# A two-layer graph network: the first batches' work in another order on four engines

### What is the reference?

```python
def _L0_gnn_ref(X, A, W, a, bias_a, bias_W):
    XW = jnp.einsum('bnf,fo->bno', X, W)
    s_j = jnp.einsum('bnf,f->bn', XW, a[0, :f])
    s_i = jnp.einsum('bnf,f->bn', XW, a[0, f:])
    Z1 = s_i[:, :, None] + s_j[:, None, :] + bias_a[None, None, :]
    den = jnp.exp(Z1)
    num = jnp.einsum('bik,bkj->bij', A, den)
    nz = num != 0
    att = jnp.where(nz, den / jnp.where(nz, num, 1.0), 0.0)
    buf = jnp.einsum('bij,bjf->bif', att, XW)
    return jnp.einsum('bij,bjf->bif', A, buf) + bias_W

def _L1_gnn_ref(clip, adj_mat, W, bias, prelu_a):
    clip_fc = jnp.einsum('bnf,of->bno', clip, W)
    graph_o = jnp.einsum('bnm,bmo->bno', adj_mat, clip_fc) + bias
    return jnp.where(graph_o >= 0, graph_o, prelu_a[0] * graph_o)

h = jnp.maximum(_layernorm(x), 0.0)
x = x + _L0_gnn_ref(h, adj, ...)
h = jnp.maximum(_layernorm(x), 0.0)
x = x + _L1_gnn_ref(h, adj, ...)
```

### Which lines change?

It changes only the order in which four engines issue the same instructions. On VectorE dots(0,1) and w(0) come before stats1(1), and dots(1,1) with w(1) after x1(0). On TensorE column_sums(0) goes in after three chunks of R(0), turn_sum(0) after R(0), and the chunks of R(1), column_sums(1), turn_sum(1) and the product of batch 0 are interleaved in another way. On ScalarE relu_centred(1) comes after keep_turned(0), column_exponentials(1) after normalise(0,1), relu_centred(2) before keep_turned(1), and relu_centred(4) before keep_turned(3). On GpSimd add_bias, set_up_bias, e_parts and the variances change places.

```diff
@@ -308,26 +308,26 @@
             variance1(1)
             add_bias(0, 1)
             e_parts(1)
-            pool.wait_ge(g_ready, 1)
             add_bias(1, 0)
-            add_bias(1, 1)
+            root2(0, 0)
             set_up_bias()
-            root2(0, 0)
             root2(0, 1)
             lower_part(0, 0)
+            add_bias(1, 1)
             variance1(2)
             lower_part(0, 1)
-            e_parts(2)
+            pool.wait_ge(g_ready, 2)
             add_bias(2, 0)
             add_bias(2, 1)
+            e_parts(2)
+            variance1(3)
             variance2(1)
-            variance1(3)
+            add_bias(3, 0)
+            add_bias(3, 1)
             lower_part(1, 0)
             lower_part(1, 1)
             e_parts(3)
             variance2(2)
-            add_bias(3, 0)
-            add_bias(3, 1)
             for t in range(3, B):
                 at(variance1, t + 1)
                 pool.wait_ge(g_ready, t + 1)
@@ -483,22 +483,22 @@
             dve.wait_ge(wa_done, 1)
             dots(0, 0)
             row_exponents(0)
-            stats1(1)
             dots(0, 1)
             column_exponents(0)
             column_weights(0)
+            stats1(1)
+            g_parts(0)
             dots(1, 0)
             row_exponents(1)
-            g_parts(0)
-            dots(1, 1)
-            column_exponents(1)
             add_attention(0, 0)
             stats2(0, 0)
             moments2(0, 0)
-            column_weights(1)
             add_attention(0, 1)
             stats2(0, 1)
             moments2(0, 1)
+            dots(1, 1)
+            column_exponents(1)
+            column_weights(1)
             stats1(2)
             stats1(3)
 
@@ -639,19 +639,19 @@
             act.wait_ge(rows_done, 1)
             run(rows_sb[:], GT[:, 0, 0:2 * F + 1], ACT.Copy).then_inc(rows_ready, 1)
             row_exponentials(0)
-            relu_centred(1)
             column_exponentials(0)
             copy_sum(0)
             keep_turned(0)
+            relu_centred(1)
             row_exponentials(1)
-            column_exponentials(1)
             normalise(0, 0)
             upper_part(0, 0)
+            normalise(0, 1)
+            column_exponentials(1)
+            upper_part(0, 1)
             copy_sum(1)
-            normalise(0, 1)
-            upper_part(0, 1)
+            relu_centred(2)
             keep_turned(1)
-            relu_centred(2)
             set_up_bias()
             row_exponentials(2)
             relu_centred(3)
@@ -672,11 +672,8 @@
             copy_product(1, 1)
             copy_sum(3)
             for t in range(3, B):
-                if t == 3:
-                    keep_turned(t)
                 at(relu_centred, t + 1)
-                if t > 3:
-                    keep_turned(t)
+                keep_turned(t)
                 normalise(t - 1, 0)
                 upper_part(t - 1, 0)
                 normalise(t - 1, 1)
@@ -817,28 +814,28 @@
 
             set_up()
             pe.wait_ge(pick_ready, P // 32)
-            row_sums(0, range(0, 2))
+            row_sums(0, range(0, 3))
             column_sums(0)
+            row_sums(0, range(3, CHUNKS))
             turn_sum(0)
-            row_sums(0, range(2, CHUNKS))
             spread_projection(0)
             weighted(0)
 
-            row_sums(1, range(0, 1))
-            row_sums(1, range(1, 2))
+            row_sums(1, range(0, 2))
+            product(0, 0, range(0, HT), (0,))
             row_sums(1, range(2, 3))
+            product(0, 1, range(0, HT), (0,))
             column_sums(1)
-            for h in range(2):
-                product(0, h, range(0, HT), (0,))
-            turn_sum(1)
             product(0, 0, range(0, HT), (1,))
             row_sums(1, range(3, CHUNKS))
             product(0, 1, range(0, HT), (1,))
+            turn_sum(1)
+            product(0, 0, range(HT, T), (0,))
             spread_projection(1)
             weighted(1)
-            for part in range(2):
-                for h in range(2):
-                    product(0, h, range(HT, T), (part,))
+            product(0, 1, range(HT, T), (0,))
+            for h in range(2):
+                product(0, h, range(HT, T), (1,))
 
             row_sums(2)
             pe.wait_ge(bias_ready, 3)
```

### What did one profiled run look like?

The page is one execution under the profiler, slowest core; times in us unless marked ns, Lnnn a source line. Parts: engine busy times, 40 slices in busy tenths (PEclk is TensorE's granted clock), DMA queues, the critical chain, the costliest instruction groups (busy, mean ns, idle before and its releaser), DMA issues.

```text
span 143.9 us, 4514 instructions
## 1 busy us (share of the span) xinstructions
PE 120.6 (84%) x1624; PEld 80.8 (56%) x1624; DVE 117.0 (81%) x623; ACT 81.7 (57%) x219; POOL 88.1 (61%) x165
## 2 busy tenths in 40 slices
PE   0602682499997999979999999999999999999990
PEld 0302572236676844974398448844984497437880
DVE  2569589994998999689998999899989936995454
ACT  4165300578946913597299429943993459297150
POOL 0169665595568769969888978787878604550000
PEclk9999999999999599999999999999999999999999
DMA  4999999999969961999299999995999331203313
GB/s 128 422 430 428 421 419 402 427 417 421 367 221 424 426 266 30 376 419 418 83 335 372 418 353 344 371 421 203 362 375 420 132 150 68 82 0 146 125 46 125
DMA packets 7511, 42.43 MB, mean 295 GB/s; under 512 B 833, under 2 KB 1346, under 8 KB 3394
## 3 DMA queue, kind: packets, MB, share of 16 engines
q1 hardware_dynamic: 6624, 39.32, 68.5%
q10 hardware_dynamic: 866, 2.82, 5.0%
HBM read 37.95 MB, written 4.19 MB: 293 GB/s over the span
## 4 chain that ended last, share of the span: by engine, by line
PE 66%; DVE 16%; ACT 11%; DMA 3%; issue 2%; POOL 1%; ACTq 0%; DVEq 0%
PE GT L779 36%; PE Y L814 7%; ACT r_sb L565 6%; PE R L736 6%; PE Q L747 6%; DVE prod_sb L376 4%; PE S L756 3%; DMA x_sb<-x 3%; DVE x_sb L425 2%; DVE st_sb L367 2%; ACT h_sb L589 2%; PE Y L811 2%; DVE st_sb L432 2%; PE S L766 2%; PE S L762 1%
## 5 line engine op out<-in xcount | busy, mean ns | idle before, releaser
L779 PE MATMUL GT<-adj_sb,hi_sb 128*128 128x512 bf16 x120 | 32.4, 404 | 2.3 <-ACT hi_sb L596 2.3
L779 PE MATMUL GT<-adj_sb,lo_sb 128*128 128x512 bf16 x120 | 30.9, 388 | 0.0
L589 ACT ACTIVATE h_sb<-x_sb,nb_sb,rs_sb 128x128 f32<-128x128 f32 x64 | 26.2, 481 | 7.1 <-POOL nb_sb L271 7.1
L376 DVE SCALAR_TENSOR_TENSOR prod_sb<-r_sb,WA 128x128 f32<-128x128 f32 x128 | 27.9, 282 | 2.2 <-ACT r_sb L565 2.2
L289 POOL TENSOR_TENSOR lo_sb<-h_sb,hi_sb 128x512 f16<-128x512 f32 x14 | 16.2, 1158 | 11.6 <-ACT hi_sb L596 11.1
L565 ACT ACTIVATE r_sb<-x_sb,nm_sb 128x128 f32<-128x128 f32 x64 | 19.6, 389 | 5.9 <-DVE nm_sb L370 5.3
L283 POOL TENSOR_TENSOR xb_sb<-x_sb,rows_sb 128x512 f32<-128x512 f32 x16 | 20.9, 1314 | 1.7 <-DVE g_sb L414 1.7
L779 PEld LDWEIGHTS GT<-adj_sb,hi_sb 128*128 128x128 f16 x120 | 11.7, 99 | 17.4 <-issue 2.9
L736 PE MATMUL R<-e_sb,adj_sb 128*128 128x3 bf16 x512 | 14.9, 165 | 6.6 <-POOL e_sb L278 3.9
L779 PEld LDWEIGHTS GT<-adj_sb,lo_sb 128*128 128x128 f16 x120 | 11.5, 97 | 15.3 <-DVE lo_sb L455 0.4
L736 PEld LDWEIGHTS R<-e_sb,adj_sb 128*128 128x128 bf16 x512 | 14.3, 98 | 8.9 <-issue 8.4
(11 more groups left out here) (110 smaller groups left out, 170.1 us busy)
## 6 DMA issues: line engine op xcount, KB each, us to landing
adj_sb<-adj SPq DMA_DIRECT2D x32, 1024.0 KB, 11.5
x_sb<-x SPq DMA_DIRECT2D x8, 512.0 KB, 12.2
out<-out_sb ACTq DMA_DIRECT2D x5, 512.0 KB, 9.7
out<-out_sb SPq DMA_DIRECT2D x2, 512.0 KB, 2.6
out<-out_sb SPq DMA_DIRECT2D x1, 256.0 KB, 2.6
weights_sb<-weights ACTq DMA_DIRECT2D x1, 197.0 KB, 4.2
out<-out_sb SPq DMA_DIRECT2D x1, 128.0 KB, 1.9
out<-out_sb SPq DMA_DIRECT2D x2, 64.0 KB, 1.6
```

The costliest lines, as they stand in the source:

```text
L376: ins = stt(prod_sb[:, u, :], r1_sb[b % X_RING][:, u, :], ROOT / 2.0, WA[:, i, :], ALU.mult, ALU.mult, accum_out=dots_sb[:, i, u:u + 1])
L589: ins = run(h2_sb[:, u, :], x1_sb[b % X1_RING][:, u, :], ACT.Relu, scale=rs2_sb[s][:, u:u + 1], bias=nb2_sb[s][:, u:u + 1])
L779: ins = mm(GT[:, h, :], (hi_sb, lo_sb)[part][b % RING][:, c, :], adj_hi[b % ADJ_RING][:, HT * h:HT * (h + 1), c, :], start=(c == 0 and par ...
```

### What were the times without the change?

| | before |
|---|---|
| median of 3 | 146.9 us (146.39 to 146.97) |
| profiled execution | 146.22 us, its span 143.9 us |
| TensorE matmul busy | 120.6 us (84%) |
| VectorE busy | 117.0 us (81%) |
| GpSimd busy | 88.1 us (61%) |
| ScalarE busy | 81.7 us (57%) |
| chain that ended last | TensorE 66%, VectorE 16%, ScalarE 11%, DMA 3% |
| DMA | 42.43 MB, mean 295 GB/s; 419 GB/s in the stretch from 16 to 30 us |
| adjacency chunk | 1,024 KB each, 32 issues |
| TensorE busy by stretch | 0 to 16 us: 4.12; 16 to 30: 7.93; 30 to 45: 14.09; 45 to 60: 14.91; 60 to 76: 15.13; 76 to 90: 13.98 |

### What was predicted before the run?

TensorE, almost without a gap from about 45 us, was taken as the bound; +0.3 us at start-up and -0.8 later gave -0.5, a little more if the half-rate stretch shrinks: 146.9 to 146.2 us, range 144.9 to 147.7.

### Faster or slower?

Slower: a run takes 0.71% more time than it did.

The changed kernel is slower. Over 17 executions its median is 147.88 us against 146.78 us for the kernel before, and the ratio is 1.0071 (95% interval 1.0047 to 1.0095), about 1.0 us more. The ratios here leave disturbed executions out, which the medians do not, so the two can differ by some tenths of a per cent. The profiled execution took 147.88 us, its span is 145.7 us; the profiled one of before had 143.9 us, so the traces show 1.8 us of difference where the timing has 1.0. Single executions of either kernel differ by a microsecond and more, and the mean granted clock of TensorE differs between them.

The account below looks back on a forecast made before the run.

Parts of the forecast that it names:

- the sum for the start-up: Batches 0 to 3, VectorE from g_parts(1) to w(2) without slack: a change of -0.2 to +1.0 us, likeliest +0.3.
- only frees GpSimd: GpSimd, later part: moving add_bias(3) away from variance2(2) was said to free GpSimd and nothing more; no time given.
- the adjacency chunk: Start-up: R(0) now waits for batch 0's last chunk, expected about 17.1 us, so R(0) can end near 17.6.
- The clock term: TensorE's half-rate stretch near 47 to 50 us might shrink, giving a little more than the -0.5 us sum.
- The two terms of the prediction: Start-up to w(2), +0.3 us, and the closed TensorE gap before the product of batch 2, -0.8 us: -0.5 us.
- The prediction's way to the other side: Chunk late, g(1) 1.2 us later, half-rate stretch 0.8 us longer, only 0.8 won back: 148.1 us; slower had chance 0.22.
- the 13 us named: Start-up on VectorE: w(0) no longer waits behind stats1(1), so it comes near 13 us, not 15.01.
- the good case: Start-up: if batch 0's last adjacency chunk lands by 16 us, g(0) gains up to 1.8 us instead of about 0.5.
- less than was feared: VectorE pays: column_weights(1) waits some 1.5 us behind normalise(0,1), filling the 1.98 us wait for R(1).
- The later term: Loop's first turn: relu_centred(4) ahead of keep_turned(3) brings hi(2) about 1.5 us earlier, closing TensorE's 0.82 us gap: -0.8 us.

### Why was the prediction wrong?

The prediction was 146.2 us, faster by 0.5 us, with a range of 144.9 to 147.7. Measured were 147.88 us against 146.78; by the ratio the changed kernel is 0.7% slower.

**The main cause.** The new order puts GpSimd's long operations (bias additions of 1.28 us, lower parts of 1.16 us) over small VectorE steps with two operands in SBUF, and these stand still until GpSimd is done. Five steps that take 0.17 us elsewhere took 1.15, 0.80, 1.20, 1.09 and 0.88 us, each ending 0.02 to 0.03 us after the GpSimd operation beneath it, and w(2) reached TensorE 1.90 us late. With nothing but waits on GpSimd that keep it off these steps (four added, and one operation put behind a wait that was there), all five took 0.17 us, g(1) and w(2) came 1.02 us earlier, and the ratio to the kernel before fell from 1.0071 to 0.998. GpSimd's new order alone, in the old kernel, made that slower by 1.2% (interval 0.2 to 2.2%) and made w(2) late by 1.89 us, with stalled steps of 1.00, 0.81 and 0.86 us. The Trainium skill, SBUF — State Buffer, section "Who interferes with whom", says that a VectorE instruction with two SBUF inputs contends with a GpSimd instruction that reads SBUF, and that whoever comes first keeps the shared interface for its whole instruction. By that rule, the traces agree: the stalled steps started 0.08 to 0.38 us behind a GpSimd operation, or in the midst of a pair, and waited for its end, while work with an operand in PSUM kept its time under the same additions: 0.28 us for a dot product, 1.12 us for four blocks of x1.

**How the 1.8 us between the two profiled executions add up.** w(2) was 1.90 us late at TensorE. Of these 1.02 went with the waits on GpSimd; the other 0.88 stayed, 0.21 at g(1) and 0.67 from g(1) to x1(1), where Q(1) came late. From there to the column sums of batch 3 another 0.88 us came on, most of it at a lower granted clock. The gap that closed before the product of batch 2 gave 0.99 us back.

**The step that failed** was the sum for the start-up, "-0.2 to +1.0 us; likeliest +0.3" up to w(2). Measured were +1.90 us. It moved VectorE's instructions about with fixed durations, and it gave GpSimd's moves no price at all; "only frees GpSimd" was all that it said of them. Up to the take-up of R(1) the number was good, +0.31 us, but that was luck: VectorE came there 0.34 us after R(1) only because of three stalls that the sum did not have. Without them it waited 0.74 us for R(1). Then g(1), with a stalled last step of 1.09 us, was at +1.23 us, and row_exponents(2), stalled at 0.88 us, came behind it. The trace of the kernel before showed the price already: a small step of 0.94 us at 21.12 ended with a bias addition, and one of 0.92 us at 29.55 with a lower part.

**Not all stalls counted.** The three early ones held VectorE up for about 2.6 us (3.15 less 0.51), but VectorE had had 1.98 us to spare before R(1), and x1(0) came early. With only the two late ones taken away the ratio was 0.997, with all five 0.998, the same within the noise. Behind R(1) VectorE has no slack, and there 0.92 and 0.71 us go straight to w(2).

**A second cost was hidden behind the first.** The prediction looked at TensorE only for the adjacency chunk. The change also puts four products of batch 0 ahead of Q(1). While g(1) was late that hardly showed (a wait of 0.38 us for g(1)); with the stalls gone, g(1) was there at 35.64 us, Q(1) started at 36.38, and VectorE waited 0.62 us for it. With Q(1) put first again as well, the way from g(1) to w(2) was 0.64 us shorter and the kernel took 144.50 us, 1.1% under the kernel before, a part of it from the clock.

**The clock term had the wrong sign.** The two terms of the prediction give 146.4 us; the last 0.2 us down to 146.2 was the hope that the half-rate stretch near 47 to 50 us would shrink. It grew: the granted clock of 45 to 60 us was 0.77 instead of 0.89, after TensorE had waited 1.99 us for w(2), and the product of batch 1 took 0.6 us longer. The Trainium skill, TensorE: Matmul & The Clock Gate, Part 1, says that this clock has two rates only, half and full; this trace agrees, with 0.50 in the whole windows of the stretch. The Trainium skill says in the same part that the clock is lowered when the engine has been idle; the changed kernel agrees with that, but with Q(1) put first the half-rate stretch of 38 to 41 us came after no wait longer than 0.35 us since 28 us. The length of the stretch doesn't follow from the wait for w(2) either: after the same wait of 1.32 us it ended at about 54 us with all five steps kept free of GpSimd, and at about 51 us with only the two late ones kept free. What sets it stays open.

The clock is also a rival for a part of the loss, and it isn't wholly ruled out. None of the 17 executions of the changed kernel had a mean granted clock above 0.977, and they took 147.07 us or more. With all five steps kept free, executions at 0.976 and 0.977 took 146.65 to 147.25 us and two at 0.985 took 145.89 and 146.06 us. That GpSimd made w(2) late by 1.02 us is shown in the traces. How much of the 1.0 us of the timing this cost by itself, and how much through the clock, is not shown.

**The prediction's way to the other side** came near in its numbers by luck. It had g(1) 1.2 us late and 0.8 us from the clock, with 0.8 us won back, for 148.1 us. Measured were 1.23 us at g(1), 0.88 us behind w(2), and 147.88 us. But its cause was a late adjacency chunk, and the chunk was early.

**What was right.** w(0) came at 12.81 us, near the 13 us named. The last chunk of batch 0 was there at about 16.1 us, between the 17.1 estimated and the 16 named as the good case, R(0) was taken up at 16.70 us, and g(0) gained 0.5 us as said, though for another reason: 1.49 us were won and 0.98 us lost again to a stalled step. VectorE's new order took less than was feared: with the stalls gone, VectorE waited 1.12 us to compute w(1), not 1.5, and 0.74 of the 1.98 us before R(1) were left; g(1) was 0.2 us later than before because R(1) was. The later term, -0.8 us for relu_centred(4) ahead of keep_turned(3), held: the 0.82 us gap is gone, and that edit alone gave a ratio of 0.9957, about 0.6 us. With GpSimd kept off the five steps, the rest of the change came out level with the kernel before (0.998, interval 0.9929 to 1.003), that term included, which fits the 0.88 us that stayed at w(2).

### What carries over to other kernels?

When work of GpSimd is moved, look which of VectorE's small steps come to lie under its long operations, and price every step with two operands in SBUF at up to the GpSimd operation's full length (here 1.0 us on a step of 0.17 us); a wait that seems needless can be what keeps them apart, and a wait added to an engine with slack can win time. Price only those stalls behind which the waiting engine has no slack. And when one cost is taken out, look at what the engine waits for next before counting the gain.

### What did the runs show of the hardware that was not expected?

- A GpSimd operation that is long but small does not do this: in the changed kernel the power of 128x8 elements ran from 15.78 for 1.65 us, and the steps of g(0) at 16.91, 17.00 and 17.35 under it took 0.17, 0.16 and 0.17 us, until the bias addition began at 17.40. So being held for the whole length of a GpSimd operation was seen for operations on 128x512 elements, not for this one. Operations on 128x128 hold VectorE up for their shorter time: a step at 26.47 took 0.40 us, to 26.87, under a subtraction that ran from 26.43 to 26.85.
- Large VectorE steps pay too: the scale_negative step of 128x512 elements, 0.75 us at 46.72 in the kernel before, took 1.62 us at 48.63 in the changed kernel, begun under a pair of bias additions that ran from 47.17 for 2.53 us.
- GpSimd pays in its turn: with the five steps kept free, the same step came at 47.60, between the two additions of the pair, and took 1.32 us, to 48.92; the pair from 47.09 then took 2.96 us instead of 2.53.
- The mean granted clock of one kernel differs between executions on one chip, and the time with it: with the five steps kept free and Q(1) put first, executions at 0.996 to 1.000 took 144.05 to 144.51 us and those at 0.975 to 0.985 took 145.53 to 145.81 us. So one profile of each kernel can show a difference of 1.8 us where the ratio of many executions gives 1.0.
